# A two-layer cross-attention kernel: new order and new division of work between the engines, with one way of exponentials in layer 1

**Profiler page.** One profiled execution on the slowest core, in us unless ns is written; L12 is line 12 of the kernel. 1 busy time (PEld: TensorE's weight loads), 2 busy tenths in 40 slices (PEclk: granted clock), 3 DMA queues, 4 the chain that ended last, 5 costly groups with the idle time before them and its releaser, 6 DMA issues. The chain is left out here.

```text
span 165.9 us, 3348 instructions; the slowest of 8 cores (160.7 to 165.9 us)
## 1 busy us (share of the span) xinstructions
PE 147.8 (89%) x1141; PEld 120.4 (73%) x1141; DVE 123.8 (75%) x349; ACT 70.7 (43%) x214; POOL 72.2 (44%) x82
## 2 busy tenths in 40 slices
PE   7899989589999999899999996998689979798970
PEld 5688867467888778899899975885469756575750
DVE  0569476599899747799798199569542899999983
ACT  3135141089599952323023201240022589799600
POOL 1243650697423646280450076056594224554311
PEclk9999999987999999999999999999689999999999
DMA  5988669993783120535558306713000000000002
GB/s 150 251 252 220 176 96 225 347 268 115 149 327 130 47 83 0 138 121 193 187 140 253 119 0 183 258 65 126 0 4 0 0 0 6 2 0 4 0 33 93
DMA packets 7199, 19.75 MB, mean 119 GB/s; under 512 B 784, under 2 KB 1552, under 8 KB 7184
## 3 DMA queue, kind: packets, MB, share of 16 engines
q1 hardware_dynamic: 7184, 19.55, 39.8%
HBM read 19.02 MB, written 0.52 MB: 118 GB/s over the span
## 5 line engine op out<-in xcount | busy, mean ns | idle before, releaser
L566 ACT ACTIVATE pr<-pr,nmax 128x256 f32<-128x256 f32 (+1 forms) x64 | 28.3, 447 | 11.4 <-DVE nmax L755 11.4
L755 DVE CUSTOM_DVE_ANT_0 pr<-bank,madd 128x128 f32<-128x128 f32 (+1 forms) x96 | 25.6, 329 | 1.3 <-PE bank L1136 0.7
L601 ACT ACTIVATE pr<-bank,columns_sb 128x256 f32<-128x256 f32 x16 | 7.6, 477 | 30.5 <-PE bank L321 29.5
L1136 PE MATMUL bank<-columns_sb,pr 128*128 128x128 f32 x128 | 17.0, 276 | 0.9 <-ACT pr L572 0.8
L1136 PEld LDWEIGHTS bank<-columns_sb,pr 128*128 128x128 f32 x128 | 14.2, 141 | 4.3 <-issue 1.4
L469 POOL TENSOR_TENSOR pr<-pr,nmax 128x512 f32<-128x512 f32 x8 | 8.3, 1040 | 14.5 <-DVE nmax L755 14.4
L873 DVE CAST KThi<-pr 128x256 fp32r<-128x256 f32 x16 | 7.1, 446 | 7.4 <-PE bank L321 7.4
L289 POOL TENSOR_SCALAR ring0hi<-raw 128x1024 fp32r<-128x1024 f32 (+1 forms) x6 | 6.4, 1069 | 13.4 <-DMA raw<-units 6.9
L566 ACT ACTIVATION_READ_ACCUMULATOR pr<-pr,nmax 128x1 f32 x64 | 12.2, 191 | 0.0
L289 POOL TENSOR_SCALAR ring1hi<-raw 128x1024 fp32r<-128x1024 f32 (+1 forms) x6 | 6.9, 1152 | 11.3 <-PE bank L321 7.8
L578 ACT ACTIVATE pT<-bank 128x512 f32<-128x512 f32 x19 | 10.9, 595 | 1.5 <-PE bank L1136 1.3
(11 more groups left out here) (216 smaller groups left out, 458.7 us busy)
## 6 DMA issues: line engine op xcount, KB each, us to landing
raw<-units SPq DMA_DIRECT2D x24, 512.0 KB, 4.2
raw<-pieces SPq DMA_DIRECT2D x8, 384.0 KB, 5.2
x_rows_sb<-x_rows SPq DMA_DIRECT2D x1, 512.0 KB, 12.8
bo_all<-rows SPq DMA_DIRECT2D x2, 256.0 KB, 8.9
raw<-units SPq DMA_DIRECT2D x2, 256.0 KB, 9.8
out<-nrm SPq DMA_DIRECT2D x2, 256.0 KB, 2.0
bv_all<-rows SPq DMA_DIRECT2D x1, 256.0 KB, 10.3
w_all<-rows SPq DMA_DIRECT2D x1, 256.0 KB, 10.6
```

What stands on the lines that cost most here:

```text
L566: last = nc.scalar.activation(part, part, ACT.Exp, bias=nmax[t][:, j * blocks + i:j * blocks + i + 1], scale=-1.0, accum_out=den[t][:, at: ...
L601: nc.scalar.activation(g[f % GS], bank(("up", f))[:, 0:N], ACT.Gelu_apprx_tanh, bias=column(B1 + f))\
L755: last = nc.vector.tensor_tensor_reduce(pr[t][:, j, cols], bank(("S", n, j))[:, cols], madd[:, e, :], -scale, FAR, ALU.add, ALU.min, nmax[ ...
L1136: mm = nc.tensor.transpose(bank(("P", n, j))[:, i * P:(i + 1) * P], pr[n % 2][:, j, i * P:(i + 1) * P], ident)
```

**Timings so far.**

| what | before |
|---|---|
| time, median of 3 (lowest, highest) | 170.95 us (169.59, 171.13) |
| span of the profiled execution | 165.9 us (slowest of 8 cores; fastest 160.7) |
| busy: TensorE, VectorE, ScalarE, GpSimd | 147.8, 123.8, 70.7, 72.2 us |
| VectorE busy, 70 to 80 and 80 to 90 us (MLP) | 9.86 and 8.93 of 10 us |
| VectorE and ScalarE busy, 130 to 140 us (layer 1) | 9.73 and 8.60 of 10 us |
| granted TensorE clock, 30 to 40, 110 to 120, 120 to 130 us | 0.83, 0.89, 0.94 |
| last matmul of the MLP begins | 121.25 us |

**Task.**

```python
# per batch entry; x: 128 rows of 512 ("hidden"), ctx: 128 rows of 512
# layer 0: 16 heads of 32, keys and values over [ctx, x], queries from x
q = x @ q_w + q_b
kv = concat([ctx, x]) @ kv_w + kv_b
attn = softmax(where(mask, q @ k.T / 32, -inf))
h = (attn @ v) @ out_w + out_b + x
h = h * rsqrt(mean(h**2) + 1e-6) * postnorm_w
y = gelu(h @ mlp_w1 + mlp_b1) @ mlp_w2 + mlp_b2 + x        # 512 -> 2048 -> 512
# layer 1: 32 query heads of 16 over 8 key heads, keys and values over ctx
q, k, v = y @ Wq + bq, ctx @ Wk + bk, ctx @ Wv + bv
attn = softmax(q @ k.T / 4 + mask)
z = (attn @ v) @ Wo + bo + y
out = (z - mean(z)) * rsqrt(var(z) + 1e-6) * gamma + beta
```

**Change tried.** The whole schedule is written anew; the arithmetic stays that of three passes.

- Loading: each of the first four units holds ctx, x and key weights of one 128-row chunk, and keys are projected before queries. There are 6 landing buffers and 9 slots; units of the MLP are loaded and used in another order, with 8 middles held in place of 4.
- Rounding: ScalarE rounds 29 parts, all MLP weights among them, GpSimd 8.
- Values of layer 0 are made by halves of the columns, those of layer 1 turned (one product of 256 columns and two transposes); the queries of layer 1 are made by rows, one entry at a time, and turned by TensorE. Entry 0's are made ahead of the end of the MLP.
- Layer 1: all sixteen banks are exponentiated as four 128-column activations with accumulated sums; GpSimd's subtractions and VectorE's sums are gone. The 17 matmuls of `stay_awake`, whose results nothing uses, are gone. ScalarE copies 3 banks of turned probabilities in place of 10. The last output projection is in two halves of 256 columns.

```diff
+                load(("K", 0))
+                load(("K", 1))
+                load_columns()
+                load(("K", 2))
+                load(("K", 3))
+                load(("Q", 0))
+                load(("Q", 1))
+                load(("V", 0))
+                load(("V", 1))
...
+ACT_ROUNDED = [
+    ("in", 0), ("K", 0), ("in", 1), ("in", 2), ("K", 3), ("q", 0), ("q", 2), ("V", 1), ("O", 1), ("m", 3), ("m", 2),
+    ("m", 0), ("m", 1), ("m", 4), ("m", 6), ("m", 7), ("m", 8), ("m", 5), ("m", 10), ("m", 9), ("m", 12), ("m", 14),
+    ("m", 11), ("m", 15), ("m", 13), ("O1", 1), ("Q1", 1), ("Q1", 0), ("O1", 0),
+]
...
+SHIFTED = [
+
+]
...
+                rounded(("K", 1))
+                rounded(("K", 2))
+                rounded(("in", 3))
+                rounded(("q", 1))
+                rounded(("q", 3))
+                rounded(("V", 0))
+                rounded(("O", 0))
                 residual0()
...
+                rounded(("KV1",))
...
-                pool.wait_ge(zeroed, 4)
+                attended_hi(2)
                 root(0, 0)
...
+                root(0, 1)
+                residual1(0)
+                residual1(1)
+                widen(4)
+                widen(5)
+                widen(6)
+                attended_hi(6)
+                widen(7)
+                root(1, 0)
                 root(1, 1)
...
-                shift(4, 1)
-                shift(4, 3)
-                shift(5, 1)
-                shift(5, 3)
...
-                root(2, 0)
-                root(3, 1)
...
+                def rounded(part):
+                    wait_landed(act, part)
+                    wait_slot(act, part)
+                    nc.scalar.activation(halves_of(part)[0], part_in(part), ACT.Copy).then_inc(act_hi, 1)
...
                 load_exp()
+                rounded(("O1", 0))
                 turned("yT", 0, hT, N)
+                turned("QT", 0, QT, 0, float(DH1) ** -0.5)
                 turned("yT", 1, hT, N)
-                act.wait_ge(bias_scaled, 1)
...
+                exp(4, 3)
                 exp(4, 0)
...
-                exp_shifted(4, 1)
+                exp(4, 1)
+                turned("QT", 1, QT, 0, float(DH1) ** -0.5)
                 exp(4, 2)
...
-                exp_shifted(4, 3)
+                exp(5, 3)
                 exp(5, 0)
...
+                inverse(4)
                 exp(5, 2)
...
+                exp(5, 1)
                 copy_probs(5, 2)
...
                 exp(6, 0)
...
+                exp(6, 1)
                 exp(6, 2)
...
+                exp(6, 3)
+                exp(7, 1)
+                exp(7, 3)
+                inverse(6)
                 exp(7, 0)
+                copy_probs(7, 3)
                 inverse(5)
...
                 exp(7, 2)
...
+                copy_probs(7, 2)
                 inverse(7)
...
+                def query1_rows(e):
+                    dve.wait_ge(row_loaded["bq1"], 16)
+                    wait_full(dve, ("Q1", e))
+                    nc.vector.tensor_tensor(q_rows[:, e, :], bank(("Q1", e))[:, :], rows["bq1"], ALU.add)\
+                        .then_inc(emptied(("Q1", e)), 1)
...
+                rest(("O1", 0))
+                mlp_result(0)
                 turned_rest("yT", 0, hT, N)
+                query1_rows(0)
+                mlp_result(1)
+                turned_rest("QT", 0, QT, 0, float(DH1) ** -0.5)
                 turned_rest("yT", 1, hT, N)
...
-                dve.wait_ge(late_loaded, 64)
+                mask(4, 3)
                 mask(4, 0)
                 mask(4, 1)
+                query1_rows(1)
                 mask(4, 2)
...
+                mask(5, 3)
                 copy_probs(4, 0)
-                total(4, 1)
+                copy_probs(4, 3)
+                turned_rest("QT", 1, QT, 0, float(DH1) ** -0.5)
+                mask(5, 2)
                 mask(5, 0)
+                copy_probs(4, 2)
+                reciprocal(4)
+                copy_probs(4, 1)
+                copy_probs(5, 3)
                 mask(5, 1)
...
-                total(4, 3)
...
+                attended(4)
+                attended_hi(4)
+                attended_lo(4)
                 mask(6, 0)
+                mask(6, 2)
                 mask(6, 1)
...
                 mask(6, 3)
...
+                copy_probs(5, 1)
+                copy_probs(5, 0)
+                copy_probs(6, 0)
                 reciprocal(5)
                 mask(7, 2)
+                mask(7, 1)
+                mask(7, 3)
                 copy_probs(6, 2)
...
+                reciprocal(6)
+                copy_probs(6, 1)
                 copy_probs(6, 3)
...
+                mask(7, 0)
+                attended(6)
+                copy_probs(7, 1)
+                attended_lo(6)
                 attended(5)
+                attended_hi(5)
+                attended_lo(5)
                 copy_probs(7, 0)
...
                 reciprocal(7)
...
                 layer_moments(0)
+                layer_centred(0)
...
-                def stay_awake(name, count):
-
-                    wait_free(name)
-                    for _ in range(count):
-                        nc.tensor.matmul(bank(name)[:, :], hT[0][:, 0, 0:P], hT[0][:, 0:2, 0:N])
...
+                def query1(e, b):
+
+                    if b == 0:
+                        wait_free(("Q1", e))
+                        pe.wait_ge(evac_hi, nth(EVACUATED, ("yT", e)))
+                    else:
+                        wait_drained(pe, ("yT", e))
+                    for h in ((0, 1), (0,))[b]:
+                        for k in every:
+                            u = ("Q1", k // 2)
+                            if k % 2 == 0 and b == 0:
+                                if h == 0:
+                                    wait_hi(pe, u)
+                                else:
+                                    wait_rest(pe, u)
+                            mm = nc.tensor.matmul(bank(("Q1", e))[:, :], hT[b][:, k, N + e * R:N + (e + 1) * R], by_rows(u)[h][:, k % 2, :],
+                                                  start=(b, h, k) == (0, 0, 0), stop=(b, k) == (1, KC - 1))
+                    if b == 1:
+                        mm.then_inc(filled(("Q1", e)), 1)
...
+                down(7, 0)
+                down(8, 0)
+                down(9, 0)
+                down(10, 0)
+                down(11, 0)
+                down(12, 0)
+                down(5, 1)
+                down(6, 1)
+                down(7, 1)
+                down(8, 1)
+                down(13, 0)
+                down(14, 0)
+                down(15, 0)
+                down(9, 1)
+                down(10, 1)
                 turn("yT", 0, y, ("A", 0))
+                down(11, 1)
+                down(12, 1)
+                down(13, 1)
+                query1(0, 0)
+                query1(0, 1)
+                down(14, 1)
+                down(15, 1)
+                turn("QT", 0, q_rows, ("Q1", 0))
+                residual("OP1", 0)
                 turn("yT", 1, y, ("A", 1))
...
-                stay_awake(('Q1', 0), 2)
...
                 scores(4)
...
-                stay_awake(('P', 4, 0), 2)
+                query1(1, 0)
+                query1(1, 1)
+                scores(5)
+                turn("QT", 1, q_rows, ("Q1", 1))
+                probs(4, 3)
                 probs(4, 0)
-                stay_awake(('S', 5, 0), 2)
...
+                residual("OP1", 1, 0)
+                residual("OP1", 1, 1)
                 probs(4, 1)
                 probs(4, 2)
...
-                stay_awake(('P', 5, 0), 4)
...
+                probs(5, 3)
+                inverse(4)
                 attend(4)
                 scores(6)
+                output("OP1", 0, 0, 0)
+                probs(5, 2)
+                output("OP1", 0, 0, 1)
                 probs(5, 1)
-                stay_awake(('I', 4), 2)
...
-                stay_awake(('S', 7, 0), 2)
+                probs(5, 0)
+                probs(6, 0)
                 scores(7)
...
                 probs(6, 1)
                 probs(6, 2)
+                attend(5)
                 probs(6, 3)
                 inverse(5)
-                stay_awake(('AV', 6), 3)
+                inverse(6)
                 attend(6)
+                probs(7, 1)
+                probs(7, 3)
+                output("OP1", 1, 0, 0, 0)
+                output("OP1", 1, 0, 0, 1)
+                output("OP1", 1, 0, 1, 0)
+                output("OP1", 1, 0, 1, 1)
                 probs(7, 0)
...
+                output("OP1", 0, 1, 0)
                 probs(7, 2)
...
+                output("OP1", 0, 1, 1)
                 inverse(7)
                 attend(7)
...
+                output("OP1", 1, 1, 0, 0)
+                output("OP1", 1, 1, 1, 0)
+                output("OP1", 1, 1, 0, 1)
+                output("OP1", 1, 1, 1, 1)
```

More of the change, by code:

```diff
@@ L51 @@
 UNIT = 1024
[L52 to L71, removed]
-FILLS = [
[21 rows of a table removed]
```

(193 more changed lines are left out.)

1233 lines of the change are left out of this document (551 added, 682 removed), and 53 rows, old and new, of tables (FILLS, LANDED, RESTS, SPLIT_SLOTS).

**Outcome.** Faster: a run takes 3.4% less time than it did.

| what | before | after |
|---|---|---|
| time of runs compared | 170.27 us (median of 4, 168.81 to 171.13) | 163.88 and 164.83 us |
| ratio, 95% interval | 1 | 0.966 (0.955 to 0.977) |
| span of the profiled execution | 165.9 us | 161.9 us |
| busy: TensorE, VectorE, ScalarE, GpSimd | 147.8, 123.8, 70.7, 72.2 us | 143.7, 116.4, 96.4, 25.5 us |

By the ratio the changed kernel takes 170.27 times 0.966, 164.5 us. The predicted time was 163 us, the range 156 to 170.

The account below looks back on a forecast made before the run. The prediction saw no single limit: VectorE's splittings were late in the MLP, and ScalarE would limit layer 1 after the change. Sum: 170.95 - 5 - 4 - 2 + 3 = 163 us, range 156 to 170.

Parts of the forecast that it names:

- Main cause: MLP stage, 80 to 116 us: VectorE's splittings are late, lengthened by GpSimd rounding; moving it to ScalarE takes 5 us off.
- The turn to layer 1: From last down projection to first exponential, 9.6 us: earlier query product, one-entry first scores, no filling matmuls; 4 us off.
- Layer 0: Ahead of the MLP: loading keys first and the freer layer 0 order give 2 us more.
- Layer 1: Exponentials: ScalarE gets 8.2 us more, holds about 31 us and is the limit; 3 us charged.
- The rival: Layer 1: without filling matmuls TensorE's clock halves, 8.2 us come on top, MLP gains only 2; about 174 us, slower 0.08.

**Why the time fell, and where the prediction was right or wrong.**

The prediction was 163 us, from 5 us off the MLP, 4 off the turn to layer 1, 2 off layer 0, and 3 us charged for ScalarE's longer work in layer 1. Measured was 0.966 of the time before (0.955 to 0.977), 164.5 us.

By the traces, core 3 of each kernel, the four terms came to 5.7 us off the MLP, 2.0 off the turn, 0.8 added ahead of the MLP and 3.0 added in layer 1. They add up to 4 us where 8 were forecast, so the closeness of 163 to 164.5 us is better than that of its terms: two of them missed, both by promising too much, and the two executions lie less far apart than the times.

**Main cause: right.** The change won in the main because GpSimd no longer rounds weights while VectorE works. With only the 20 roundings of the MLP's and of layer 1's query and output weights given back to GpSimd, and the new order of everything kept, the kernel took 0.988 of the time of the kernel before (0.982 to 0.993) in place of 0.964: 4.1 of the 6.2 us gained on that chip were lost, with 169.36 us in place of 164.94. In the trace of the kernel before a remainder of 1,024 columns takes 1.22 us alone and 2.06 us where it meets a rounding, a middle's remainder 0.42 and 1.14 us; in the MLP of the changed kernel, with GpSimd idle, all take the short times. VectorE's busy time in the MLP was 39.4 us before, 31.4 after, and 38.6 with the roundings given back; TensorE waited 3.8 us there for VectorE before, not at all after, and 2.2 us with the roundings given back. The MLP's own work went from 51.2 to about 45.5 us (48.6 with 3.1 us of the query product and a turning inside it), and from 50.1 to 45.5 in the medians over cores, so the 5 us were well sized. TensorE ran without a pause at full clock from 80 to 120 us, where it had waited 1.87 us and then worked at a lowered clock.

About half of what the given-back roundings cost, some 2.5 us, arose ahead of the first up projection, where the change as a whole had gained nothing. So moving the roundings was worth something there too, and the rest of the new order seems to have cost as much; no run parts the two.

The Trainium skill, "SBUF — State Buffer", section "Who interferes with whom", says that a VectorE instruction with two inputs in SBUF contends with a GpSimd instruction that reads SBUF, and that one with at most one such input, outside the two-port modes, does not; the loser waits for the whole instruction. The traces agree on both counts: a remainder that started 0.02 us behind a GpSimd addition of 2.39 us took 3.45 in place of 1.22 us, and masks, which take one input from PSUM and one from SBUF, stayed at 0.42 us beside a GpSimd addition of 2.40 us. The cast of a middle has one input, in SBUF, and went from 0.28 to 1.13 us beside a rounding; by that rule it would have to run in a two-port mode, which no run here shows or excludes.

**The turn to layer 1: right in kind, too large.** Four microseconds were forecast. The way from the last matmul of the MLP to the first exponential fell from 9.6 to 4.5 us, but 3.1 us of work had only been moved ahead of that matmul, so 2.0 us are gain. With the query product put back behind the MLP the first exponential came 1.1 us later, counted from the first up projection (medians over cores).

**Layer 0: the step that failed.** Two microseconds were forecast for loading keys first and a freer order; the first up projection came 0.8 us later on the slowest core and at the same time in the medians over cores (67.5 and 67.6 us). On the slowest core both kernels stop at the same place, in front of the remainder of output weights that had not been rounded, with the masks behind it in VectorE's list. VectorE stood idle for 2.77 us there in the kernel before and for 4.02 us in the changed kernel, where TensorE then waited as well (first profile before, second changed):

```profile
30.98 1.23 DVE L305 TENSOR_TENSOR ring0lo<-raw,ring0hi 128x1024 fp32r<-128x1024 f32 x1 [2.77 <-POOL ring0hi L289]
```

```profile
29.43 1.23 DVE L764 TENSOR_TENSOR ring6lo<-pT,ring6hi 128x1024 fp32r<-128x1024 f32 x1 [4.02 <-POOL ring6hi L465]
...
33.43 0.39 PE L1208 MATMUL bank<-KThi,QThi 32*128 32x256 f32 x4 [3.01 <-DVE nmax L807]
```

There the order ahead of it didn't matter, since the masks waited for weights that landed at 28.3 us. Moving that remainder behind the first masks let the masks start early and still made the kernel some 2 us slower, 167.84 in place of 164.94 us (0.977 in place of 0.964 of the kernel before): on one core it then met a GpSimd addition and took 3.45 us. That the late weights are the cause of the failed gain is read from the trace of the slowest core alone, and the variant that was to confirm it met something else. Only three of the eight cores idled so for over 1.5 us, and the way from the first mask to the first up projection didn't shrink either (medians 37.2 and 37.5 us). Why the other cores gained nothing stays open.

**Layer 1: size right, reason wrong.** Three microseconds were charged because ScalarE, with eight banks more as four exponentials of 128 columns, would be the limit. The stretch from the first exponential to the last grew by 4.0 us and what follows it shrank by 1.0, so the sum held. ScalarE's busy time in the stretch grew from 21.8 to 27.0 us and filled it. But with one exponential per bank, no minima and no sums, ScalarE's busy time fell to 12.2 us, and at full clock the stretch went from 27.3 to 26.0 us and the way from the first exponential to the end from 38.0 to 37.7 us. So ScalarE was full and not alone the limit, and at most 0.3 of the 3.0 us come off when it alone is relieved. VectorE was forecast to come out about even, with seven more copies against the eight sums that go. Its busy time in the stretch is 21.9 us in the kernel before and 24.9 us in the changed one (core 5 of both): eight more copies of turned probabilities take 5.4 us, the sums that are gone took 4.7, and splitting the attended values adds 1.9. That answers to 3 of the 4 us; that it is VectorE's list which sets the stretch is the reading that fits both, and no run shortened that list. One size was misread as well: the 0.41 us from one exponential to the next is that of the first pair, and 0.39 us is the median, so that ScalarE's added work was 7.4 and not 8.2 us. That the charge of 3 us came out right is luck.

Whether the choice of four exponentials for every bank was right is shown for these lists only. With half of the banks back to a subtraction by GpSimd and sums by VectorE the kernel took 172.77 us, and the stretch 31.2 us from start to start in place of 26.9, in lists that were not ordered anew; the kernel before, whose lists were made for that way, has the shorter stretch, 23.3 us.

**The rival**, 174 us because TensorE's clock would fall without the filling matmuls, came only in a small part. The granted clock was 1.00 from 120 to 150 us on the slowest core with none of them, though TensorE was busy for only 7.16 of 10 us in one stretch. But on three of the eight cores it had a mean of 0.94 in the stretch of the exponentials, which took 28.4 us there in place of 27.3, while the kernel before held 1.00 on all eight; none of the three was the slowest core, so the time was not set by it. The profiles behind the two variants of the exponentials show it fall further, where the waits were longer.

**What to carry to other kernels.**

Before work is given to GpSimd, look at the spread of one VectorE operation of one shape: two lengths, such as 1.22 and 2.06 us, are a sign that the two engines take turns; see in the timeline whether the long ones overlap a GpSimd instruction. A third engine with slack (here ScalarE, 43% busy) is then the place for the work. An engine at 10.00 of 10 us is not shown to be the limit: take its work away once and see whether the end moves (here by 0.3 us), on cores at the same granted clock. In lists kept in order, what stands first should be what has landed, and what is moved must be checked against what GpSimd does at its new time.

**What was not expected of the hardware.**

A 1,024-column VectorE remainder beside a GpSimd addition of two tensors took 3.45 us, nearly the sum of 2.39 and 1.22 us, which fits an engine that waits for the other's whole instruction. A cast of 256 columns, with one input in SBUF, went from 0.28 to 1.13 us beside a rounding. Exponentials of 128 columns with an accumulated sum start every 0.39 us although their 0.19 us read of the accumulator is a second instruction: it starts 0.1 us before the activation ends and runs into the next one.
